# The same instructions in newly written orders: a fused attention and graph kernel on 8 cores

**Profile.** One profiled execution on the slowest core, in us unless ns is written; L12 is line 12 of the kernel. 1 busy time (PEld: TensorE's weight loads), 2 busy tenths in 40 slices (PEclk: granted clock), 3 DMA queues, 4 the chain that ended last, 5 costly groups with the idle time before them and its releaser, 6 DMA issues.

```text
span 276.0 us, 7335 instructions; the slowest of 8 cores (274.8 to 276.0 us)
## 1 busy us (share of the span) xinstructions
PE 261.6 (95%) x2599; PEld 166.3 (60%) x2599; DVE 242.1 (88%) x683; ACT 185.9 (67%) x439; POOL 152.3 (55%) x175
## 2 busy tenths in 40 slices
...
GB/s 147 245 315 132 2 270 187 5 78 50 89 78 2 149 197 41 39 114 121 149 2 44 111 5 116 98 170 94 142 0 0 58 69 29 2 1 40 76 152 114
DMA packets 51715, 25.77 MB, mean 93 GB/s; under 512 B 43104, under 2 KB 49504, under 8 KB 51552
## 3 DMA queue, kind: packets, MB, share of 16 engines
...
q10 hardware_dynamic: 1152, 1.45, 2.2%
...
## 4 chain that ended last, share of the span: by engine, by line
PE 76%; DVE 15%; DMA 4%; issue 2%; ACT 1%; SPq 1%; DVEq 0%; ACTq 0%
PE ps L511 32%; PE ps L517 15%; PE ps L614 8%; PE ps L587 7%; PE ps L629 6%; PE ps L574 6%; DMA pt<-in_weights 4%; DVE xn L1004 2%; DVE ln_st L829 2%; DVE xn L854 2%; DVE xn L850 2%; PE ps L562 1%; PE ps L580 1%; DVE u_sb L952 1%; DVE u_sb L941 1%
## 5 line engine op out<-in xcount | busy, mean ns | idle before, releaser
L654 ACT ACTIVATE sp<-sp,neg_max 128x512 f32<-128x512 f32 x96 | 68.5, 717 | 8.5 <-DVE neg_max L796 8.4
L511 PE MATMUL ps<-w,ht 128*128 128x384 f16 x432 | 73.8, 326 | 0.4 <-DVE ht L900 0.3
L796 DVE CUSTOM_DVE_ANT_0 sp<-ps,maskb 128x512 f32<-128x512 f32 x96 | 61.8, 685 | 2.6 <-PE ps L629 2.2
L511 PEld LDWEIGHTS ps<-w,ht 128*128 128x128 f16 x432 | 41.9, 98 | 26.9 <-issue 0.8
L1082 POOL TENSOR_TENSOR w<-hf,w 128x384 f16<-128x384 f32 x32 | 30.8, 965 | 32.6 <-ACT w L753 32.5
L517 PE MATMUL ps<-ident,sp 128*128 128x128 f32 x288 | 38.1, 276 | 0.1
L672 ACT ACTIVATE pt<-ps 128x512 f32<-128x512 f32 x58 | 31.9, 595 | 8.2 <-PE ps L517 7.9
L517 PEld LDWEIGHTS ps<-ident,sp 128*128 128x128 f32 x288 | 31.8, 141 | 8.2 <-issue 4.6
L1086 POOL TENSOR_TENSOR nat<-sp,nat 128x512 f16<-128x512 f32 x24 | 28.5, 1204 | 10.5 <-ACT nat L663 10.3
L1032 POOL TENSOR_TENSOR ln_rs<-ln_mv,minus_half 128x1 f32<-128x1 f32 x32 | 19.3, 606 | 23.5 <-DVE ln_mv L831 23.2
L614 PE MATMUL ps<-w,wt 128*128 128x384 f16 x144 | 26.0, 326 | 0.0
...
## 6 DMA issues: line engine op xcount, KB each, us to landing
...
```

The costliest lines, as they stand in the source:

```text
L511: last = nc.tensor.matmul(dst, left(c, a), right(c, b), start=(n == 0), stop=(n == len(terms) - 1))
L654: nc.scalar.activation(sp[:, r, :], sp[:, r, :], ACT.Exp, bias=neg_max[:, n:n + 1], scale=-1.0, accum_out=z_att[:, n:n + 1]).then_inc(expe ...
L796: nc.vector.tensor_tensor_reduce(sp[:, r, :], ps[:, SCORE_BANKS[n % G], :], maskb[:, t, :], -SCORE_SCALE, BIG, ALU.add, ALU.min, neg_max[: ...
```

**Timings so far.**

- median time: 278.2 us
- the profiled execution's own time: 278.18 us
- its span on the slowest core (all: 274.8 to 276.0): 276.0 us
- TensorE matmuls busy: 261.6 us, 95%
- VectorE busy: 242.1 us, 88%
- ScalarE busy: 185.9 us, 67%
- GpSimd busy: 152.3 us, 55%
- mean granted TensorE clock, all cores: 0.990 to 0.994
- TensorE busy in 0 to 20 us: 15.40 of 20 us
- in 20 to 180 us: 159.9 of 160 us
- in 180 to 250 us: 68.1 of 70 us
- in 250 to 276 us: 18.22 of 26 us

**Reference program.**

```python
h = jnp.maximum(_layernorm(x, axis=-1), 0.0)            # eps 1e-5
q, k, v = heads(h @ Wq + bq), heads(h @ Wk + bk), heads(h @ Wv + bv)
scores = einsum('bhqd,bhkd->bhqk', q, k) / sqrt(HD) + beta * adj_e
scores = where(adj_e > 0, scores, -9000000000000000.0)
x = x + einsum('bhqk,bhkd->bhqd', softmax(scores), v)
h = jnp.maximum(_layernorm(x, axis=-1), 0.0)
def layer(h, params):                                   # twice
    a = softmax(einsum('bid,bjd->bij', h, h) / temper)
    delta = a * adjacency_matrix
    attn = delta / (sum(delta, -1, keepdims=True) + 1e-10)
    ctx = (attn * upper) @ (h @ wl.T + b_l) + diag(attn) * (h @ ws.T + b_s) + (attn * lower) @ (h @ wr.T + b_r)
    o = (ctx - ctx.mean(-1)) / sqrt(ctx.var(-1) + LN_EPS) * g + beta
    return relu(o)
x = x + layer(layer(h))
```

**Patch.** Every list (`PE_ORDER`, `ACT_ORDER`, `DVE_ORDER`, `POOL_ORDER`, `SP_ORDER`) and `PE_BANKS` are replaced. Each list holds the same pieces as before in another order; the sets that say which engine takes which piece, and all code, stay. The excerpt shows the start and the end of the TensorE list, the first banks, the start of ScalarE's list, the start and the end of VectorE's, the start of GpSimd's, and all of the DMA queue's.

```diff
 PE_ORDER = """
-    h1.0.0-3 qk.0.0-2 sc.0.0 qk.0.3 tu.0.0 qk.0.4 tu.0.1-2 sc.0.1 tu.0.3 v.0.0-2 sc.0.2 tu.0.4-6 v.0.3 tu.0.7-8
-    sc.0.3 tu.0.9-11 pv.0.0-1 sc.0.4 tu.0.12 ot.0.0 tu.0.13-14 ot.0.1 qk.0.5 tu.0.15 sc.0.5 tu.0.16-17 pv.0.2-3
...
-    tu.1.39 cx.0.4-5 pv.1.8-9 ot.1.8 pr.0.23 ot.1.9 cx.0.6 tu.1.44 cx.0.7 tu.1.45-47 xt.1.0 pv.1.10-11 xt.1.1
-    ot.1.10-11 pr.1.0-3 xt.1.2-3 pr.1.4 u.1.0-3 pr.1.5-11 cx.1.0-2 xt.1.4 cx.1.3 pr.1.12 xt.1.5 pr.1.13 xt.1.6
-    pr.1.14 xt.1.7 pr.1.15 u.1.4-7 pr.1.16-23 cx.1.4-7
+    h1.0.0-3 qk.0.0-2 sc.0.0 qk.0.3 tu.0.0 qk.0.4 tu.0.1-3 sc.0.1 v.0.0-2 tu.0.4 sc.0.2 tu.0.5-7 v.0.3 sc.0.3
+    tu.0.8-11 pv.0.0-1 sc.0.4 tu.0.12-14 qk.0.5 ot.0.0 tu.0.15-16 ot.0.1 sc.0.5 pv.0.2-3 tu.0.17-22 h1.1.0-3
...
+    cx.0.4-5 pv.1.8-9 pr.0.23 ot.1.8-9 tu.1.44 cx.0.6 tu.1.45 cx.0.7 tu.1.46-47 xt.1.0 pv.1.10-11 ot.1.10 xt.1.1
+    pr.1.0 ot.1.11 pr.1.1-3 xt.1.2-3 pr.1.4 u.1.0-3 pr.1.5-11 cx.1.0-2 xt.1.4 cx.1.3 xt.1.5 pr.1.12-14 xt.1.6-7
+    pr.1.15 u.1.4-7 pr.1.16-23 cx.1.4-7
 """
 
 PE_BANKS = """
-    23672367 23672672 67237267 32626736 23673672 36723672 32672672 67362736 72372372 63267627 32762736 27327323
...
+    23672367 23627362 73623723 67236723 76337623 67236723 67236736 72376237 62632763 26732762 36237623 63263262
...
 """
 
 ACT_ORDER = """
-    h1.0.0-1 wm.0.0 h1.0.2 wm.0.1 h1.0.3 co.0.0 wr.0.0 qk.0.0 wr.0.1 qk.0.1-2 xp.0.0-1 qk.0.3 xp.0.2-3 tu.0.0
...
+    h1.0.0-1 wm.0.0 h1.0.2-3 wm.0.1 co.0.0 wr.0.0 qk.0.0-1 wr.0.1 qk.0.2 xp.0.0-1 qk.0.3 tu.0.0 xp.0.2-3 qk.0.4
...
 """
 
 DVE_ORDER = """
-    la.0.0-1 lb.0.0 la.0.2 lb.0.1 la.0.3 lb.0.2 h1.0.0-1 lb.0.3 wm.0.0 h1.0.2 wm.0.1 h1.0.3 wr.0.0 qk.0.0 wr.0.1
-    qk.0.1 ms.0.0-3 qk.0.2 la.1.0 qk.0.3 mk.0.1 la.1.1-3 mk.0.2 ms.0.4-7 v.0.0-1 mk.0.3 v.0.2 qk.0.4 ms.0.8-11
...
-    u.1.4 pr.1.15 u.1.5-7 ex.1.4-5 pr.1.16 wt.1.4 pr.1.17 ex.1.6 pr.1.18 wt.1.5 pr.1.19-22 wt.1.6 pr.1.23 ex.1.7
-    wd.1.5 wt.1.7 cx.1.4 la.1.12 cx.1.5 lb.1.12 la.1.13 cx.1.6 la.1.14 lb.1.13 cx.1.7 la.1.15 lb.1.14 fo.1.1-2
-    lb.1.15 fo.1.3
+    la.0.0-1 lb.0.0 la.0.2 lb.0.1 la.0.3 lb.0.2 h1.0.0 lb.0.3 h1.0.1 wm.0.0 h1.0.2 wm.0.1 h1.0.3 wr.0.0 qk.0.0-1
+    wr.0.1 ms.0.0-1 qk.0.2 ms.0.2-3 qk.0.3 la.1.0 mk.0.1 la.1.1 qk.0.4 la.1.2-3 ms.0.4-5 mk.0.2 ms.0.6-7 v.0.0-1
...
+    pr.1.12-14 u.1.4 pr.1.15 u.1.5-7 ex.1.4-5 pr.1.16 wt.1.4 pr.1.17 ex.1.6 pr.1.18 wt.1.5 pr.1.19 wt.1.6
+    pr.1.20-22 ex.1.7 wd.1.5 wt.1.7 cx.1.4 la.1.12 pr.1.23 cx.1.5 lb.1.12 la.1.13 cx.1.6 la.1.14 lb.1.13 cx.1.7
+    la.1.15 lb.1.14 fo.1.1-2 lb.1.15 fo.1.3
 """
 
 POOL_ORDER = """
-    la.0.0-3 mk.0.0 wv.0.0 mk.0.1-2 wm.0.3 mk.0.3 la.1.0-2 ot.0.0 wm.0.4 ot.0.1 la.1.3 ot.0.2 wm.0.5 ot.0.3-4
-    wm.0.6 ot.0.5 wm.0.7 mk.1.0 ot.0.6-8 mk.1.1 ot.0.9 la.0.4-5 ot.0.10 tu.1.0-1 mk.1.2 la.0.6 ot.0.11 tu.1.2
...
+    la.0.0-3 mk.0.0 wv.0.0 la.1.0-1 mk.0.1-3 la.1.2-3 wm.0.3-4 ot.0.0 wm.0.5 ot.0.1-3 wm.0.6-7 ot.0.4-5 mk.1.0
+    ot.0.6-8 mk.1.1 la.0.4 ot.0.9 mk.1.2 ot.0.10 tu.1.0 la.0.5-6 ot.0.11 tu.1.1-3 wm.0.8 la.0.7 mk.1.3 vs.1.0-3
...
 """
 
 SP_ORDER = """
-    hw.0.0-1 hm.0.0 hr.0.0-1 hv.0.0 x1.0.0 hm.0.1-2 hb.0.0 wl.0.3 hm.0.3 wl.0.4-5 rw.0.0 wl.0.6-8 tu.1.0-2
-    ad.0.0 tu.1.3 tu.1.8-11 wt.0.0-3 tu.1.16-19 tu.1.24-27 wt.0.4 tu.1.32 wt.0.5-6 tu.1.33-35 wt.0.7 tu.1.40-43
+    hw.0.0-1 hm.0.0 hr.0.0-1 hv.0.0 x1.0.0 hm.0.1 wl.0.3 hm.0.2 hb.0.0 hm.0.3 wl.0.4 rw.0.0 wl.0.5-8 tu.1.0-1
+    ad.0.0 tu.1.2-3 tu.1.8-11 wt.0.0-3 tu.1.16-19 tu.1.24-27 wt.0.4 tu.1.32-33 wt.0.5-7 tu.1.34-35 tu.1.40-43
     ad.1.0 wt.1.0-7
 """
 
```

More of the change, by code:

```diff
@@ L104 @@
 PE_ORDER = """
-    h1.0.0-3 qk.0.0-2 sc.0.0 qk.0.3 tu.0.0 qk.0.4 tu.0.1-2 sc.0.1 tu.0.3 v.0.0-2 sc.0.2 tu.0.4-6 v.0.3 tu.0.7-8
-    sc.0.3 tu.0.9-11 pv.0.0-1 sc.0.4 tu.0.12 ot.0.0 tu.0.13-14 ot.0.1 qk.0.5 tu.0.15 sc.0.5 tu.0.16-17 pv.0.2-3
-    tu.0.18-20 h1.1.0-3 sc.0.6 pv.0.4 ot.0.2 tu.0.21 qk.1.0 ot.0.3 tu.0.22-23 sc.0.7 tu.0.24-26 qk.1.1 pv.0.5
-    sc.0.8 tu.0.27-29 ot.0.4 tu.0.30-31 qk.1.2 sc.0.9 ot.0.5 tu.0.32-33 pv.0.6-7 tu.0.34-37 sc.0.10 qk.1.3
-    tu.0.38-40 sc.0.11 ot.0.6 tu.0.41 pv.0.8-9 ot.0.7-8 sc.1.0 tu.0.42-44 ot.0.9 v.1.0 pv.0.10 tu.0.45-47 v.1.1
@@ L110 @@
[L110 to L114, removed]
@@ new lines @@
+    sc.0.6 pv.0.4 ot.0.2 tu.0.23 qk.1.0 tu.0.24 sc.0.7 tu.0.25-26 qk.1.1 ot.0.3 pv.0.5 sc.0.8 tu.0.27-30 ot.0.4
+    tu.0.31 qk.1.2 ot.0.5 sc.0.9 pv.0.6-7 tu.0.32-36 sc.0.10 tu.0.37-39 qk.1.3 tu.0.40 sc.0.11 pv.0.8 ot.0.6-7
+    tu.0.41 pv.0.9 tu.0.42-43 v.1.0 ot.0.8 tu.0.44 ot.0.9 sc.1.0 pv.0.10 tu.0.45-47 v.1.1 ot.0.10 pv.0.11 v.1.2
+    ot.0.11 sc.1.1 qk.1.4 tu.1.4 v.1.3 qk.1.5 xt.0.0-1 sc.1.2 tu.1.5-6 pr.0.0 xt.0.2 pr.0.1 xt.0.3 sc.1.3 tu.1.7
+    u.0.0-2 pr.0.2 u.0.3 tu.1.12-13 pv.1.0-1 sc.1.4 ot.1.0 pr.0.3-5 tu.1.14 pr.0.6-7 tu.1.15 sc.1.5 pv.1.2
@@ new lines @@
+    pr.0.8 ot.1.1 pr.0.9-10 ot.1.2 cx.0.0-1 tu.1.20-21 sc.1.6 cx.0.2 pr.0.11 cx.0.3 xt.0.4-5 sc.1.7 pv.1.3-4
+    ot.1.3 tu.1.22-23 pr.0.12 xt.0.6-7 pr.0.13 ot.1.4 u.0.4-6 sc.1.8 u.0.7 tu.1.28 pr.0.14 pv.1.5 tu.1.29-31
+    ot.1.5 pr.0.15-17 pv.1.6-7 sc.1.9 pr.0.18-20 sc.1.10 tu.1.36-38 pr.0.21 tu.1.39 pr.0.22 ot.1.6-7 sc.1.11
+    cx.0.4-5 pv.1.8-9 pr.0.23 ot.1.8-9 tu.1.44 cx.0.6 tu.1.45 cx.0.7 tu.1.46-47 xt.1.0 pv.1.10-11 ot.1.10 xt.1.1
+    pr.1.0 ot.1.11 pr.1.1-3 xt.1.2-3 pr.1.4 u.1.0-3 pr.1.5-11 cx.1.0-2 xt.1.4 cx.1.3 xt.1.5 pr.1.12-14 xt.1.6-7
@@ L118 @@
+    pr.1.15 u.1.4-7 pr.1.16-23 cx.1.4-7
 """
 PE_BANKS = """
-    23672367 23672672 67237267 32626736 23673672 36723672 32672672 67362736 72372372 63267627 32762736 27327323
-    26273263 26326262 67236723 26372632 76372637 26376237 63267367 23672367 23762362 73762372 37626013 72456013
-    72450613 27405164 03271564 03271506 43271054 26317054 2631
+    23672367 23627362 73623723 67236723 76337623 67236723 67236736 72376237 62632763 26732762 36237623 63263262
+    67632637 63763732 63276232 37623763 26732736 27362736 27367327 36236723 67236273 62736273 62376021 47356024
@@ L124 @@
+    37156024 73156201 54732601 54732650 14732647 50123647 5012
 """
 ACT_ORDER = """
-    h1.0.0-1 wm.0.0 h1.0.2 wm.0.1 h1.0.3 co.0.0 wr.0.0 qk.0.0 wr.0.1 qk.0.1-2 xp.0.0-1 qk.0.3 xp.0.2-3 tu.0.0
-    mk.0.1 tu.0.1-2 qk.0.4 tu.0.3 mk.0.2 xp.0.4-6 wm.0.3 xp.0.7 mk.0.3 tu.0.5-6 xp.0.8-11 tu.0.8-9 xp.0.12-14
-    pv.0.0-1 tu.0.10-12 xp.0.15 tu.0.14 xp.0.16-19 qk.0.5 tu.0.16-17 xp.0.20 pv.0.2 xp.0.21 pv.0.3 xp.0.22
-    tu.0.20 h1.1.0-3 wm.0.5 xp.0.23-24 tu.0.21 pv.0.4 xp.0.25-26 tu.0.22 xp.0.27 tu.0.24 qk.1.0 tu.0.25
@@ new lines @@
+    mk.0.1 tu.0.1-3 wm.0.3 xp.0.4 mk.0.2 xp.0.5-7 mk.0.3 tu.0.5 xp.0.8-11 tu.0.6 tu.0.8-9 xp.0.12-13 tu.0.10-11
+    pv.0.0 xp.0.14 pv.0.1 tu.0.12 xp.0.15-16 tu.0.14 xp.0.17-19 qk.0.5 tu.0.16 xp.0.20-21 pv.0.2 tu.0.17 pv.0.3
+    xp.0.22 tu.0.20-22 h1.1.0-3 xp.0.23 wm.0.5 pv.0.4 xp.0.24-26 tu.0.24 qk.1.0 tu.0.25 xp.0.27-29 qk.1.1
+    xp.0.30 pv.0.5 xp.0.31 tu.0.27-29 xp.0.32-33 tu.0.30 xp.0.34-35 mm.1.0 qk.1.2 pv.0.6 xp.0.36-37 pv.0.7
+    tu.0.32-33 xp.0.38-39 tu.0.34 tu.0.36 mm.1.1 xp.0.40 tu.0.37 xp.0.41 qk.1.3 tu.0.38 tu.0.40 xp.0.42-43
@@ new lines @@
+    tu.0.41 pv.0.8 mk.1.0 xp.0.44 mm.1.2 pv.0.9 tu.0.42-43 mk.1.1 xp.0.45-47 pv.0.10 tu.0.45 mk.1.2 tu.0.46-47
+    xp.1.0-1 pv.0.11 tu.1.0 xp.1.2 tu.1.1-2 xp.1.3-4 tu.1.3 wm.0.8 mm.1.3 qk.1.4 xp.1.5-6 xt.0.0-1 qk.1.5
+    vs.1.0-1 tu.1.5-6 mk.1.3 vs.1.2 xt.0.2 xp.1.7 vs.1.3 xt.0.3 xp.1.8-10 tu.1.8-9 xp.1.11 tu.1.10-11 xp.1.12-13
+    pr.0.0-1 ex.0.0-2 pv.1.0-1 xp.1.14 tu.1.12 xp.1.15 pr.0.2 tu.1.13 pr.0.3-5 ex.0.3 wt.0.0-1 tu.1.14 xp.1.16
+    pr.0.6 tu.1.15 wt.0.2-3 pr.0.7 pv.1.2 tu.1.16 xp.1.17-18 tu.1.17-18 xp.1.19-23 tu.1.19-21 xp.1.24-26 xt.0.4
@@ new lines @@
+    xp.1.27 xt.0.5 pv.1.3-4 tu.1.22-24 xt.0.6-7 xp.1.28 tu.1.25 xp.1.29 tu.1.26-27 xp.1.30 pr.0.12 xp.1.31
+    pr.0.13 ex.0.4-5 tu.1.28 ex.0.6 wt.0.4 pv.1.5 tu.1.29-30 pr.0.14 xp.1.32 wt.0.5 tu.1.31-32 ex.0.7 pr.0.15-16
+    wt.0.6 xp.1.33-35 tu.1.33-34 pv.1.6-7 tu.1.35 pr.0.17-18 xp.1.36-39 wt.0.7 tu.1.36-38 xp.1.40 tu.1.39
+    pr.0.19 tu.1.40 xp.1.41-42 tu.1.41-42 xp.1.43-44 tu.1.43 xp.1.45 pv.1.8-9 xp.1.46-47 tu.1.44 fo.0.1
+    tu.1.45-47 xt.1.0 pv.1.10-11 xt.1.1 fo.0.2-3 xt.1.2-3 pr.1.0-4 ex.1.0-1 wt.1.0-1 pr.1.5-6 ex.1.2-3 pr.1.7
```

43 lines of the change are left out of this document (22 added, 21 removed).

**Estimate beforehand.** The prediction took TensorE to bound the kernel. It summed 278.2 - 1.0 (start) + 0.0 (second norm's turns) to about 277.3 us, with a range of 275.9 to 278.9 us.

**After the run.** New time over old: 0.9965, so close to no change.

The changed kernel takes 277.09 us (median of 11 runs, 276.73 to 277.84) against 278.20 us before: a ratio of 0.9965, 95% interval 0.9952 to 0.9978. Ratios and intervals leave out single executions near 325 us, in which some cores ran at a lower granted clock; three of the experiments' medians hold one such execution each, which moves them by at most 0.3 us.

A forecast was written before the change was run, and what follows sets the result against it.

The forecast's parts named there:

- The first scores start 0.97 us earlier, and this reaches the end: Kernel start: with `qk.0.1` ahead of the second weight's rest, scores follow the projections, gaining 0.97 us through to the end.
- From 20 to 180 us another order can win nothing that the profile shows: TensorE from 20 to 180 us: hardly ever stops, so reordering the same matmuls wins nothing the profile shows.
- The turns of the second norm wait 1.4 us in all, and may save or cost some tenths: Middle of the kernel: spreading `ot.1.10`, `ot.1.11` and `pr.1.0` among these turns may save or cost tenths; summed as 0.0.
- The tail will stay: Last 6 us, without matmuls: VectorE's list is unchanged from the first `cx.1.5` on, so no change was expected.
- The side on which it might have ended slower: 20 to 60 us stretch: missed handovers lose the start's gain and as much again, about 279.6 us; slower by over 0.5%: 0.13.

**Why the prediction was right in time and wrong in where it came from.**

The forecast was 277.3 us, with a range of 275.9 to 278.9; the measured time is 277.09 us, a ratio of 0.9965 (0.9952 to 0.9978). The sum was 278.2 - 1.0 + 0.0, which is 277.2 and was given as 277.3. That the number held was luck: the one gain in the sum, 1.0 us at the start, did not come, and gains of 1.64 us on TensorE and losses of 0.85 us in places that the sum put at nothing came instead.

**The main cause.** The change gains on TensorE by many small handovers between pieces that wait less than before, and by shorter waits at the second norm of graph 1. Between fixed points with the same pieces behind them, TensorE became 0.65 us faster in the stretch from 38 to 103 us, 0.68 us between 184 and 204 us, and 0.31 us between 204 and 265 us; it lost 0.27 us between 103 and 184 us, and 0.58 us went on VectorE behind the last TensorE piece. With the new lists only up to 102 us and the old ones behind, the kernel took 277.21 us, a ratio of 0.9956 (0.9939 to 0.9974): this part alone does as well as the whole. With the new lists only from 183 us on it took 277.99 us, 0.9990 (0.9977 to 1.0003).

**"The first scores start 0.97 us earlier, and this reaches the end": wrong.** ScalarE and VectorE now handle the projection `qk.0.1` ahead of the rest of the second weight. The 0.97 us of idle TensorE was read on the slowest core, and six of the other seven had at most 0.21 us of it. And the price was taken from the wait that went, without the next one: the weight that was put behind `qk.0.1` is what the next projection, `qk.0.3`, needs. It was noted that its low half would end just as it is needed, near 18 us; on the slowest core of the changed kernel it ended at 18.47 us, and the projection started at 18.58 us after a wait of 0.84 us. With this move alone in the old lists the kernel took 278.74 us, 1.0022 (0.9993 to 1.0051). Another part of the start does gain. VectorE's fourth norm tile now goes ahead of the second turned tile's low half, and the fourth turn, which waited 0.29 to 0.34 us for it on every core before, has no listed wait on any core now: from the third turn to the first projection TensorE needs 1.81 us on the mean of the cores, not 2.12. But from the first scores to the next projection it needs 1.14 us, not 0.76. Up to 38 us the profile of the changed kernel is ahead by 0.11 us on the mean of the cores, which is less than the cores differ. This part was not run by itself, and what the start is worth as a whole stays open within some 0.3 us.

**"From 20 to 180 us another order can win nothing that the profile shows": wrong.** It took a busy share of 100% for an engine without slack. Between 39 and 103 us the profile shows 63.98 of 64 us busy before and 64.00 after, and yet of two cores that entered the stretch 0.03 us apart the one with the new lists left it 0.61 us earlier. Before, ten handovers in this stretch took 0.03 to 0.16 us more than the shortest of their kind, 0.75 to 0.77 us in all on every core; now two do, 0.11 us in all. The largest is a turn behind a score group that started 0.92 us after that group and now starts 0.76 us after it. None is long enough to be listed as idle time. The Trainium skill, Perfetto Trace Analysis, section Identifying the Most-Contended Engine, says that the matmul row's busy share does not tell how near a kernel is to its limit, since matmuls are pipelined. By that rule, the traces agree: 0.65 us was won inside a full row.

**"The turns of the second norm wait 1.4 us in all, and may save or cost some tenths": right in place, but the row was misread and the term was put at 0.0.** The row of 1.4 us holds four waits, and 0.75 us of it belong to the first norm at the start. The two waits at the second norm of graph 1 were 0.27 and 0.40 us; both are gone from the list of waits, while the wait of the product behind the turns rose from 0.35 to 0.64 us. The stretch around them went from 20.94 to 20.26 us.

**"The tail will stay": wrong by 0.58 us.** VectorE's list was seen to be the same from `cx.1.5` (the second of TensorE's four last pieces) on, but not what would run beside it. From there VectorE has about 2.5 us of work for each tile and TensorE delivers one each 2.44 us, so every lengthened instruction counts. On one core, GpSimd's masking of the last blocks began at 261.44 us, and the two scalings of a norm beside it took 1.02 and 0.91 us. With the old order of the last pieces it began 0.2 us into the second one, and they took 0.61 and 0.62 us. The loss goes with this from core to core: on the six cores of the changed kernel where both scalings are lengthened the last sum comes 8.21 to 8.23 us behind TensorE's last piece, and on the two where only the second is, 7.80 us. With ScalarE's and VectorE's last pieces put back in the old order, the last sum followed TensorE's last piece by 7.54 us as before, not 8.12, and the kernel took 276.96 us, 0.9948 (0.9931 to 0.9965). The Trainium skill, SBUF — State Buffer, section Who interferes with whom, says that a VectorE instruction with two SBUF inputs contends with a GpSimd instruction that reads SBUF, and that one with at most a single such input, outside VectorE's two-port modes, does not. The trace agrees on both: the scalings read a tile and a row from SBUF, and those that began during the masking stretched, while the statistics, which read one tile, took 0.55 us beside the masking, as they do elsewhere.

**The side on which it might have ended slower** was a missed handover worth about 1.4 us, a price from the same misread row. The change loses 0.27 us between 103 and 184 us in this way; its largest wait stands at a mixing product near 178 us, which on the slowest core waits 0.38 us for GpSimd's low half of its operand. A large one appeared in an experiment: with the new lists up to 204 us and the old bank digits behind, one product waited 1.47 us for a bank that VectorE had not yet read out, and the kernel took 278.57 us, 1.0021 (1.0009 to 1.0034). The same lists with the digits renumbered took 276.91 us.
